# Two-layer graph attention block: score factors and LayerNorm passes kept in PSUM, small work moved between engines, short matmuls added at the start

### Which function is being tuned?

```python
def _gat_heads(x, adj, W, a):
    Wh = jnp.einsum('bnf,hfo->bhno', x, W)
    f1 = jnp.einsum('bhno,ho->bhn', Wh, a[:, :O])
    f2 = jnp.einsum('bhno,ho->bhn', Wh, a[:, O:])
    e = f1[:, :, :, None] + f2[:, :, None, :]
    e = jnp.where(e > 0, e, LEAKY_ALPHA * e)
    e = jnp.where(adj[None, None] > 0, e, NEG_INF)
    attn = jax.nn.softmax(e, axis=-1)
    return jnp.einsum('bhnm,bhmo->bhno', attn, Wh)
h = jax.nn.elu(_gat_heads(x, adj, W_heads, a_heads))          # 4 heads
h = jnp.transpose(h, (0, 2, 1, 3)).reshape(B, N, -1)
out = jax.nn.elu(_gat_heads(h, adj, W_out[None], a_out[None])[:, 0])
ffn = jnp.maximum(out @ w1 + b1, 0.0) @ w2 + b2
y = layernorm(ffn + out) * ln_gamma + ln_beta
return layernorm(x + y)                                       # x: 32 x 256 x 256
```

### What was edited?

- `f_split`, `factors`, `f2_split`, `factors2`: the combined score rows are written into the second half of the PSUM bank that holds the raw ones, and read from there; the two SBUF tiles are gone. The bank is now free after `factors`.
- The LayerNorm passes `scale1`, `add_res`, `stats2` work in place in the PSUM bank of `ffn_out`; only `norm_out` writes SBUF. The bank is now free after `norm_out`.
- `u_split` goes from VectorE to ScalarE (`u_hi`) and GpSimd (`u_lo`); `masks` goes from GpSimd to VectorE; the copy of the two f2 columns goes from VectorE to ScalarE (`f2_twins`).
- `bias_rows` uses other buffers, its load is issued later, and GpSimd does it after `norm(0, 1)` rather than before `xt_lo(2)`.
- `keep_warm`: three 128x256 matmuls on constants after each of the four `a_rows`.
- The orders of all engines and the table of banks are new.

```diff
-            return {"f": f_sp_done, "f2": f2_sp_done, "z2": logits2_done, "t2": pt2_lo_done, "o": o_elu_done,
+                return ln2_out(*at)
+            return {"f": lr_done, "f2": lr2_done, "z2": logits2_done, "t2": pt2_lo_done, "o": o_elu_done,
...
+            def u_lo():
+                pool.wait_ge(u_hi_done, 1)
...
+                for c in range(FC):
+                    for e in range(2):
+                        ins = nc.gpsimd.tensor_tensor(lo[:, c, :, :, e], u_sum[:, c, :, :], hi[:, c, :, :, e],
+                                                      ALU.subtract)
...
-            wheads_lo(1), wheads_lo(2), wheads_lo(3), xt_lo(1), masks(), bias_rows(), xt_lo(2), norm(0, 0), norm(0, 1)
+            wheads_lo(1), wheads_lo(2), wheads_lo(3), u_lo(), xt_lo(1), xt_lo(2), norm(0, 0), norm(0, 1), bias_rows()
...
+            def keep_warm():
+                for _ in range(3):
+                    nc.tensor.matmul(bank[BANK["wh", 0, 0]][:, 0:N], ones_r[:, 0:P], ones_r[:, :], start=True, stop=True)
...
-            a_rows(0), a_rows(1), a_rows(2), a_rows(3), project(0, 0), project(0, 1), project(0, 2), f_rows(0)
-            project(0, 3), f_rows(1), project(1, 0), scores(0, 0), scores(0, 1), scores(0, 2), project(1, 1)
+            a_rows(0), keep_warm(), a_rows(1), keep_warm(), a_rows(2), keep_warm(), a_rows(3), keep_warm()
+            project(0, 0), project(0, 1), project(0, 2), project(0, 3), f_rows(0), project(1, 0), project(1, 1)
+            scores(0, 0), f_rows(1), scores(0, 1), scores(0, 2), project(1, 2), project(1, 3), scores(0, 3), f_rows(2)
...
+            def u_hi():
+                act.wait_ge(u_done, 4)
...
+                        ins = copy(hi[:, c, :, :, e], u_sum[:, c, :, :])
...
+            def f2_twins(g, mc):
+                act.wait_ge(f2_sums_done, NC * g + mc + 1)
+                cols = f2pad[:, g % 2, mc, 0:FCOLS].rearrange("p (j e) -> p j e", e=2)
+                copy(cols[:, :, 1], cols[:, :, 0]).then_inc(f2_cols_done, 1)
...
-                nc.scalar.activation(ln[:, g % 2, c, :], ln[:, g % 2, c, :], ACT.Identity, scale=rs2[:, g, c:c + 1],
+                nc.scalar.activation(ln[:, g % 2, c, :], bank[BANK["r", g, c]][:, 0:O], ACT.Identity, scale=rs2[:, g, c:c + 1],
...
-                else:
-                    dve.wait_ge(lr_done, g)
-                nc.vector.scalar_tensor_tensor(out=f_sp[:, :], in0=f_hi[:, :], scalar=row_w[:, 2:3],
-                                               in1=bank[BANK["f", g]][:, 0:N], op0=ALU.mult,
-                                               op1=ALU.add).then_inc(f_sp_done, 1)
+                ps = bank[BANK["f", g]]
+                nc.vector.scalar_tensor_tensor(out=ps[:, N:2 * N], in0=f_hi[:, :], scalar=row_w[:, 2:3],
+                                               in1=ps[:, 0:N], op0=ALU.mult, op1=ALU.add).then_inc(f_sp_done, 1)
...
-                nc.vector.tensor_scalar(L[:, :], f_sp[:, :], row_w[:, 0:1], row_w[:, 1:2], ALU.mult, ALU.add)
+                f_sp = bank[BANK["f", g]][:, N:2 * N]
+                nc.vector.tensor_scalar(L[:, :], f_sp, row_w[:, 0:1], row_w[:, 1:2], ALU.mult, ALU.add)
                 for h in range(H):
-                    ins = nc.vector.tensor_scalar(R[:, h, :], f_sp[:, :], row_h[:, 1, h:h + 1], row_h[:, 0, h:h + 1],
+                    ins = nc.vector.tensor_scalar(R[:, h, :], f_sp, row_h[:, 1, h:h + 1], row_h[:, 0, h:h + 1],
                                                   ALU.mult, ALU.add)
...
-                dve.wait_ge(f2_sums_done, n + 1)
-                nc.vector.tensor_copy(cols[:, :, 1], cols[:, :, 0]).then_inc(f2_cols_done, 1)
...
-                nc.vector.scalar_tensor_tensor(out=ln[:, g % 2, c, :], in0=ln[:, g % 2, c, :],
+                ps = bank[BANK["r", g, c]]
+                nc.vector.scalar_tensor_tensor(out=ps[:, 0:O], in0=ps[:, 0:O],
                                                scalar=rs1[:, g, c:c + 1], in1=x_buf[:, g, c * O:(c + 1) * O],
```

More of the change, by code:

```diff
@@ L137, in gat_block @@
         u_terms = att[:, :, :, :].rearrange("p s c n -> p (s c) n")
+        b12_hi = rt[0][0:2, 1, :, :].rearrange("p c n -> p (c n)")
         raw_adj = elu_w[:, 0, :].bitcast(I32)
-        raw_b12 = elu_w[0:2, 1, :]
-        b12_hi = elu_w[0:2, 2, :].bitcast(F32R)
+        raw_b12 = raw_a[0:2, late:late + 2 * O]
         bank = [ctx.enter_context(nc.psum_tensor(f"bank{i}", [P, 512], F32)) for i in range(8)]
@@ L252, in _ @@
             sp.wait_ge(u_done, 4)
+            sp.dma_start(raw_b12, b12.partition_broadcast(2)).then_inc(b12_loaded, 16)
             sp.dma_start(a_out_b[:, :], a_out.partition_broadcast(P)).then_inc(ao_loaded, 16)
@@ L300, in xt_lo @@
                                         ALU.subtract).then_inc(xt_lo_pool, 1)
+            def u_lo():
+                pool.wait_ge(u_hi_done, 1)
+                hi, lo = (t[:, :, :].rearrange("p c (h r) -> p c h r", h=H)[:, :, :, 0:4].rearrange(
+                    "p c h (j e) -> p c h j e", e=2) for t in u_in)
+                for c in range(FC):
+                    for e in range(2):
+                        ins = nc.gpsimd.tensor_tensor(lo[:, c, :, :, e], u_sum[:, c, :, :], hi[:, c, :, :, e],
+                                                      ALU.subtract)
+                ins.then_inc(u_made, 1)
             def wout_lo(j):
@@ L311, in w12_lo @@
                 nc.gpsimd.tensor_tensor(part[1], raw_w12, part[0], ALU.subtract).then_inc(w12_lo_done, 1)
[L313 to L316, removed]
             def bias_rows():
@@ L378, in rstd2 @@
                                         ALU.pow).then_inc(rs2_done, 1)
-            wheads_lo(1), wheads_lo(2), wheads_lo(3), xt_lo(1), masks(), bias_rows(), xt_lo(2), norm(0, 0), norm(0, 1)
[L381 to L387, removed]
+            wheads_lo(1), wheads_lo(2), wheads_lo(3), u_lo(), xt_lo(1), xt_lo(2), norm(0, 0), norm(0, 1), bias_rows()
+            norm(0, 2), wout_lo(0), norm(0, 3), xt_lo(3), wout_lo(1), norm(1, 0), h_lo(0, 0), h_lo(0, 1), norm(1, 1)
+            norm(1, 2), h_lo(0, 2), norm(1, 3), h_lo(0, 3), norm(2, 0), w12_lo(), h_lo(1, 0), h_lo(1, 1), residual(0)
+            norm(2, 1), norm(2, 2), norm(2, 3), h_lo(1, 2), h_lo(1, 3), norm(3, 0), norm(3, 1), h_lo(2, 0), h_lo(2, 1)
+            norm(3, 2), h_lo(2, 2), norm(3, 3), residual(1), norm2(0), h_lo(2, 3), h_lo(3, 0), norm2(1), h_lo(3, 1)
+            h_lo(3, 2), o_lo(0), o_lo(1), norm2(2), rstd1(0, 0), residual(2), rstd1(0, 1), rstd1(1, 0), o_lo(2)
+            rstd2(0, 0), rstd2(0, 1), rstd1(1, 1), rstd2(1, 0), residual(3), rstd1(2, 0), rstd2(1, 1), rstd1(2, 1)
+            rstd1(3, 0), rstd1(3, 1), rstd2(2, 0), rstd2(2, 1), rstd2(3, 0), rstd2(3, 1)
         @block.tensor
@@ L556, in _ @@
[L556 to L565, removed]
@@ new lines, in _ @@
+            project(2, 0), transpose(0, 0), scores(1, 0), transpose(0, 1), scores(1, 1), project(2, 1), scores(1, 2)
+            attend(0, 0), transpose(0, 2), project(2, 2), scores(1, 3), attend(0, 1), project(2, 3), scores(2, 0)
+            transpose(0, 3), attend(0, 2), project(3, 0), transpose(1, 0), attend(0, 3), scores(2, 1), f_rows(3)
+            attend(1, 0), transpose(1, 1), project_out(0, 1, 0), project_out(0, 1, 1), transpose(1, 2)
+            project_out(0, 0, 0), attend(1, 1), project_out(0, 0, 1), scores(2, 2), project_out(0, 0, 2)
@@ new lines, in _ @@
+            transpose(1, 3), project_out(0, 1, 2), project_out(0, 1, 3), scores(2, 3), project_out(0, 0, 3)
+            project(3, 1), attend(1, 2), scores(3, 0), transpose(2, 0), attend(1, 3), project(3, 2), attend(2, 0)
+            transpose(2, 1), project_out(1, 1, 0), f2_rows(0), project_out(1, 0, 0), project(3, 3), scores(3, 1)
+            transpose(2, 2), attend(2, 1), project_out(1, 0, 1), project_out(1, 1, 1), scores(3, 2)
+            project_out(1, 0, 2), transpose(2, 3), project_out(1, 1, 2), scores(3, 3), attend(2, 2)
@@ new lines, in _ @@
+            project_out(1, 0, 3), project_out(1, 1, 3), transpose(3, 0), attend(2, 3), transpose(3, 1)
+            project_out(2, 1, 0), f2_rows(1), project_out(2, 0, 0), scores2(0), project_out(2, 1, 1), attend(3, 0)
+            attend(3, 1), project_out(2, 0, 1), transpose(3, 2), project_out(2, 1, 2), project_out(2, 0, 2)
+            scores2(1), transpose(3, 3), attend(3, 2), transpose2(0), project_out(2, 1, 3), project_out(2, 0, 3)
+            attend(3, 3), attend_out(0), transpose2(1), f2_rows(2), project_out(3, 1, 0), project_out(3, 1, 1)
@@ L574, in _ @@
+            attend_out(1), project_out(3, 0, 0), scores2(2), project_out(3, 0, 1), project_out(3, 0, 2)
+            project_out(3, 0, 3), project_out(3, 1, 2), project_out(3, 1, 3), ffn_in(0), f2_rows(3), ffn_in(1)
+            transpose2(2), scores2(3), ffn_out(0, 0), ffn_out(0, 1), attend_out(2), transpose2(3), ffn_out(1, 0)
+            ffn_out(1, 1), attend_out(3), ffn_in(2), ffn_in(3), ffn_out(2, 0), ffn_out(2, 1), ffn_out(3, 0)
+            ffn_out(3, 1)
         @block.scalar
@@ L589, in wheads_hi @@
```

(120 more changed lines are left out.)

50 lines of the change are left out of this document (removed), and 30 rows, old and new, of the table BANK.

### Where does the old version spend its time?

The page is one execution under the profiler, slowest core; times in us unless marked ns, Lnnn a source line. Parts: engine busy times, 40 slices in busy tenths (PEclk is TensorE's granted clock), DMA queues, the critical chain, the costliest instruction groups (busy, mean ns, idle before and its releaser), DMA issues.

```text
span 134.9 us, 2631 instructions; the slowest of 8 cores (132.6 to 135.0 us)
## 1 busy us (share of the span) xinstructions
PE 120.8 (90%) x830; PEld 108.6 (81%) x830; DVE 110.4 (82%) x355; ACT 99.7 (74%) x234; POOL 82.2 (61%) x99
## 2 busy tenths in 40 slices
PE   6999999999999999999999989996999799858600
PEld 6534788888989999999999979996999799858500
DVE  6448939978988858999696978599989898999981
ACT  4351169999999999989999799976897448563310
POOL 5078962166098998284899782767461613756780
PEclk9999999999999999999999999999999999999975
DMA  4996986500200000000000000000000000102113
GB/s 130 146 262 204 302 208 153 156 5 2 78 0 0 5 0 2 0 7 0 0 0 2 5 0 0 0 0 0 5 0 0 2 5 0 39 0 78 39 39 117
DMA packets 3618, 6.71 MB, mean 50 GB/s; under 512 B 403, under 2 KB 1427, under 8 KB 3477
## 3 DMA queue, kind: packets, MB, share of 16 engines
q1 hardware_dynamic: 3604, 6.56, 18.1%
q10 hardware_dynamic: 2, 0.01, 0.0%
HBM read 5.52 MB, written 1.05 MB: 49 GB/s over the span
## 4 chain that ended last, share of the span: by engine, by line
PE 61%; DVE 18%; ACT 11%; issue 6%; POOL 1%; POOLq 0%; DVEq 0%; ACTq 0%
PE bank L405 37%; PE bank L478 6%; PE bank L413 5%; PE bank L452 4%; DVE raw_a L898 3%; PE bank L442 3%; PE bank L547 2%; ACT ht_hi L577 2%; DVE f2pad L903 2%; ACT raw_b L686 2%; ACT elu_w L647 2%; DVE raw_a L1008 2%; ACT att L629 2%; ACT pt_hi L577 1%; DVE raw_a L1000 1%
## 5 line engine op out<-in xcount | busy, mean ns | idle before, releaser
L345 POOL TENSOR_TENSOR ht_lo<-elu_w,ht_hi 128x512 fp32r<-128x512 f32 x15 | 19.4, 1294 | 10.1 <-ACT ht_hi L577 10.0
L331 POOL TENSOR_TENSOR att<-att,inv 128x512 f32<-128x512 f32 x16 | 16.6, 1042 | 12.0 <-DVE inv L868 12.0
L478 PE MATMUL bank<-wo_hi,ht_hi 128*128 128x256 f32 x64 | 18.4, 288 | 0.0
L405 PE MATMUL bank<-pt_hi,proj_hi 128*128 128x256 f32 x64 | 18.3, 286 | 0.0
L405 PE MATMUL bank<-pt_hi,proj_lo 128*128 128x256 f32 x64 | 18.1, 282 | 0.0
L405 PE MATMUL bank<-pt_lo,proj_hi 128*128 128x256 f32 x64 | 18.0, 282 | 0.0
L478 PE MATMUL bank<-wo_hi,ht_lo 128*128 128x256 f32 x64 | 17.9, 279 | 0.0
L478 PE MATMUL bank<-wo_lo,ht_hi 128*128 128x256 f32 x64 | 17.9, 279 | 0.0
L629 ACT ACTIVATE att<-att,negmax 128x256 f32<-128x256 f32 x32 | 16.0, 515 | 0.4 <-DVE negmax L860 0.4
L405 PE MATMUL bank<-wh_hi,xt_hi 128*128 128x512 f32 x32 | 13.9, 436 | 0.0
L577 ACT ACTIVATE proj_hi<-bank 128x512 fp32r<-128x512 f32 x16 | 9.5, 601 | 5.8 <-PE bank L405 5.7
(11 more groups left out here) (140 smaller groups left out, 400.2 us busy)
## 6 DMA issues: line engine op xcount, KB each, us to landing
x_buf<-in_x_t SPq DMA_DIRECT2D x4, 256.0 KB, 7.5
raw_a<-in_w_heads SPq DMA_DIRECT2D x4, 256.0 KB, 5.3
raw_b<-in_w_out SPq DMA_DIRECT2D x1, 1024.0 KB, 6.0
x_buf<-in_x_rows SPq DMA_DIRECT2D x4, 256.0 KB, 6.2
out_y<-raw_a SPq DMA_DIRECT2D x8, 128.0 KB, 1.9
raw_a<-in_w SPq DMA_DIRECT2D x1, 512.0 KB, 6.8
elu_w<-in_adj SPq DMA_DIRECT2D x1, 256.0 KB, 7.0
a_out_b<-in_a_out SPq DMA_DIRECT2D x1, 256.0 KB, 5.4
```

What stands on the lines that cost most here:

```text
L331: nc.gpsimd.tensor_tensor(att[:, s, :, :], att[:, s, :, :], inv[:, s, :].unsqueeze(2).broadcast_to([P, NC, N]), ALU.mult).then_inc(probs_d ...
L345: nc.gpsimd.tensor_tensor(flat(ht[1][:, s, :, :]), elu_w[:, (i - 1) % ELU_SLOTS, :], flat(ht[0][:, s, :, :]), ALU.subtract).then_inc(h_lo_ ...
L405: mm = nc.tensor.matmul(ps, lhs(a, i), rhs(b, i), start=(start and i == 0 and j == 0), stop=(last_stop and i == n - 1 and j == 2))
L478: mm = nc.tensor.matmul(ps[:, 0:O], ht[s][:, slot, oc, mc * P:(mc + 1) * P], wo[t][:, k, :], start=(k == 0 and j == 0), stop=(k == KC - 1 ...
```

### How fast was the old version?

| | before |
|---|---|
| median of 3 runs | 137.43 us |
| profiled execution | 136.96 us, span of its slowest core 135.0 us |
| TensorE matmul busy | 120.8 us (90% of the span) |
| VectorE busy | 110.4 us (82%) |
| ScalarE busy | 99.7 us (74%) |
| GpSimd busy | 82.2 us (61%) |
| chain that ended last | TensorE 61%, VectorE 18%, ScalarE 11%, issue 6% |

### What did the forecast say?

TensorE was taken to set the pace after the opening, with a VectorE LayerNorm tail at the end. Terms 4 - 0.3 + 0.5 + 0.5 = 4.7 us off 137.4 gave 132.7 us, between 129.8 and 135.8.

### Faster or slower?

Change in run time: +2.7%.

| | after | before, same comparison |
|---|---|---|
| median | 140.5 us (4 runs, 140.2 to 141.9) | 137.13 us |
| ratio to before | 1.0266, 95% interval 1.0184 to 1.0348 | |
| span of the profiled execution's slowest core | 140.0 us (the execution took 141.88 us) | 135.0 us |
| TensorE matmul busy | 127.9 us (91%) | 120.8 us (90%) |
| VectorE / ScalarE / GpSimd busy | 107.7 / 100.5 / 79.9 us | 110.4 / 99.7 / 82.2 us |

Ratios leave out single executions that took over 1.5% more than the fastest of the same kernel, or in which the cores of one die were over 1% longer at a lower clock; here that is one of the four before, of 234.98 us (the other three took 136.75 to 137.43 us). The kernel became slower by 2.7%, with an interval wholly above 1, where 3.4% faster was forecast.

The account below looks back on a forecast made before the run.

Parts of the forecast that it names:

- 4 us to gain in the opening: Opening: 2.6 us from shorter R factors of graph 0, plus most of 1.7 us of work lost to the lower clock after that wait.
- 0.7 us elsewhere: Outside the opening: minus 0.3 us for masks on VectorE, 0.5 us for f2 column copies, 0.5 us for the tail.
- I count zero: Opening: twelve short matmuls add 1.4 to 2.9 us but may end the half-speed stretch earlier; net effect priced at zero.
- an earlier rise of the clock and the wait for the u sums: Opening: half-speed stretch, about 1 us lost at 6.8 to 10 us, may end earlier; first scores wait for VectorE's u sums anyway.
- The step of the R factors: Opening: graph 0's four R factors fall from 3.96 to 1.4 us, 2.6 us less, all on the path since TensorE waited 2.4 us.
- the fall of the clock behind it: After the R-factor wait: clock 0.83 over 20 to 30 us costs 1.7 us of work; most comes back without the gap.
- The term of 1.4 us for the four factors: Opening: with source in PSUM and bias rows moved away, graph 0's four R factors were priced at 1.4 us.
- GpSimd's work on the bias rows: Opening: graph 0's R factors take 3.96 us, using SBUF while GpSimd works on bias rows there; graph 1's take 1.37 us.
- The two terms of 0.5 us: Later: 0.5 us from TensorE's 2.4 us wait for f2 column copies, and 0.5 us from a relieved VectorE in the LayerNorm tail.
- Taking those passes through PSUM: LayerNorm tail on VectorE: doing its passes in PSUM was counted as even, no gain or loss.
- The 0.3 us for the masks on VectorE: VectorE: the u split leaves for ScalarE and GpSimd at about equal cost, but masks arrive, counted as minus 0.3 us.
- The way to the other side: Middle: fuller ScalarE makes TensorE wait, longer-held PSUM banks delay last tiles, about 138.5 us; slower by over 2% given 0.05.

### Why was the prediction wrong?

The prediction saw 4 us to gain in the opening and 0.7 us elsewhere, put twelve short matmuls on constants, added to keep TensorE busy, at zero, and forecast 132.7 us; measured were 140.5 us. In what follows a slow-opening core is one whose TensorE runs the broadcasts of a_heads (eight passes) at half clock, in 7.19 us; on a fast-opening core they take 3.8 to 4.1 us. The profiled execution before has four cores of each kind.

**The main cause.** The twelve short matmuls between the four broadcasts of a_heads make the kernel slower, and the rest of the change has no net effect on the time. Without them the changed kernel took 0.9998 times the time before (0.9983 to 1.0013); the kernel before with them alone took 1.0283 times (1.0264 to 1.0301), the whole change 1.0266 times. On a slow-opening core the four groups of three take 0.94, 0.94, 0.94 and 0.81 us, and each broadcast takes 2.0 us between its start and that of the next matmul where it took 1.8 us (7.12 us for four in one block). Sum: 3.6 + 0.9 = 4.5 us, and the first product of the projection moved from 11.72 to 16.23 us, by 4.5 us; the end of the slow-opening cores moved from 133.7 to 134.8 us without the short matmuls to 138.2 to 138.7 us with them (and 140.0 us on one whose clock was lower near the end).

**The step that failed: "I count zero" for the short matmuls.** I had priced them at 1.4 to 2.9 us and let an earlier rise of the clock and the wait for the u sums (sums over the broadcast a_heads that VectorE makes for the score rows) cancel that. They cost 4.5 us at the first product, and neither cancelled it. The clock did not rise earlier: on slow-opening cores it rose at 19.9 to 20.3 us with the short matmuls and at 16.0 to 17.3 us without them. Nor did it stay up: on fast-opening cores it fell at 7.7 to 8.6 us before and at 7.7 to 8.3 us after. Before, the broadcasts were over or all but over by then (8.4 to 8.6 us); after the change two of the four were still to come, and ran at half clock. The timeline of core 3 after the change:

```profile
4.60 1.12 PE L417 MATMUL bank<-raw_b,ones_r 1*128 1x512 f32 x2
...
6.20 1.12 PE L417 MATMUL bank<-raw_b,ones_r 1*128 1x512 f32 x2
...
7.79 2.07 PE L417 MATMUL bank<-raw_b,ones_r 1*128 1x512 f32 x2
9.79 1.01 PE L423 MATMUL bank<-ones_r 128*128 128x256 f32 x3
```

The first two broadcasts take 1.12 us, the third 2.07 us. On such cores the first product moved from 8.3 to 9.6 us to 13.3 to 13.5 us. And the u sums gave no slack to hide in, as they themselves wait for the broadcasts: on core 7 they start at 9.77 us after the change, against 8.52 us before. With the twelve in one block behind the broadcasts the first product moved by only 2.7 us and the kernel by 1.0 us (1.0074 times the time before): there the projection of slow-opening cores found the full clock 1.1 to 2.6 us behind its start, where without them it ran 4.2 to 5.6 us at half clock. So in one block ahead of the projection the short matmuls paid back part of their price, 1.7 of 2.7 us; mixed with one-row matmuls they paid back 0.7 of 4.5 us on slow-opening cores.

**The step of the R factors: true on the core it was read from, not on the ones that set the time.** The prediction took the wait for the four R factors of graph 0, and the fall of the clock behind it, for time on the path of the whole kernel, worth 4 us. It was read on one core, whose factors took 3.96 us. The same trace has four slow-opening cores with the factors at 1.37 to 1.38 us and spans of 134.7 to 134.9 us, against 135.0 us for that core. They had begun the projection 3.4 us later, at 11.7 us, because their broadcasts ran at half clock. Taking the stall away could not bring the time under theirs. Without the short matmuls this is what happened. Two cores that opened like that one ended at 130.5 and 129.8 us, 4.5 and 5.2 us under its 135.0 us, near the 4.7 us of gain that the prediction had added up. Two other fast-opening cores ended at 132.6 and 133.0 us, slow-opening ones at 133.7 to 134.8 us, and the time did not move.

**The term of 1.4 us for the four factors was mis-sized.** Reading from PSUM they take 1.9 us. The timeline of core 0 after the change:

```profile
25.90 1.89 DVE L863 TENSOR_SCALAR R<-bank,row_h 128x256 fp32r<-128x256 f32 x4
```

One takes 0.53 us where it took 0.41 us from SBUF. The Trainium skill, "VectorE: DVE Perf Modes", section "Why PSUM operands drop a tier", has the fast mode for fp32 use both SBUF read ports, which a PSUM operand rules out; the traces agree in direction (median 534 against 406 ns). What PSUM bought is steadiness: all 16 after the change lie between 528 and 539 ns, though on core 7 a subtraction of GpSimd in SBUF (25.41 to 26.72 us) ran beside the first of them; before, on core 3, they lay between 401 and 2660 ns.

**What stalled the factors: GpSimd, but the bias rows only in part.** The prediction put the long factors down to GpSimd's work on the bias rows. This is the longest pass, on core 3 before, and what GpSimd did beside it:

```profile
17.63 2.66 DVE L845 TENSOR_SCALAR R<-f_sp,row_h 128x256 fp32r<-128x256 f32 x1
```

```profile
17.64 1.27 POOL L324 TENSOR_TENSOR b12r<-elu_w 2x512 fp32r<-2x512 f32 x1
18.89 1.25 POOL L299 TENSOR_TENSOR xt_lo<-x_buf,xt_hi 128x512 fp32r<-128x512 f32 x1
```

The first of the two operations is the last one for the bias rows, the second makes a low part of x and has nothing to do with them. On all eight cores before, 31 of the 224 passes that make L and R factors took over 0.43 us; all 31 ran beside an operation of GpSimd and ended 0.14 to 0.16 us behind its end. After the change, with the source in PSUM, 192 of 224 ran beside one, and all took 0.51 to 0.55 us. The Trainium skill, "SBUF — State Buffer", section "Who interferes with whom", describes a port pair that VectorE's two-port modes and GpSimd take in turns, the loser standing still until the other's instruction is over; the traces agree, with the 0.14 to 0.16 us. What the bias rows alone cost no run shows: in the one that moved them (with 22 warm-up matmuls on both sides), the factors were no longer long on either side.

**The two terms of 0.5 us, for TensorE's wait for the f2 columns and for the LayerNorm tail.** The 2.4 us wait for the copies did vanish. On slow-opening cores TensorE's last matmul ended at 125.0 to 125.5 us without the short matmuls, against 126.6 to 127.1 us before. But from there to the end of the span core 0 then took 9.1 us, where core 7 before took 8.0 us: VectorE was 4.94 of 5 us busy at 125 to 130 us, so TensorE's gain met VectorE's queue of LayerNorm passes. Taking those passes through PSUM was even, as forecast (480 against 476 ns for the residual pass), except that the last pass on VectorE takes 0.54 instead of 0.41 us. TensorE also got a new wait of 1.7 us, for the low part of the second layer's output, in place of one of 2.0 us for the low part inside the feed-forward. The 0.3 us for the masks on VectorE was not isolated by a run. With 22 warm-up matmuls on both sides, and comparable executions, the change without the short matmuls was worth 0 to 0.5 us.

**What held.** TensorE sets the pace after the opening and passes on what the opening gives or costs: 4.5 us at the first product became 3.9 us at the last matmul and 3.8 us of span on slow-opening cores. The way to the other side that the prediction named, ScalarE as the new limit and banks held too long, did not occur: with those parts of the change in place and the short matmuls out, the time was that of before.

### What carries over to other kernels?

Read the opening on several cores before pricing it: one core's stall is worth nothing if other cores, with no such stall, end at the same time for another reason. Matmuls added to hold a clock are a sure cost at the clock that is there when they run, and a gain only if the trace shows the clock up behind them; in one block right ahead of the real work they cost 1.0 us here, between matmuls that everything else waits for 3.7 us. Before blaming one piece of another engine's work for a stall, look at which instruction's end the stall ends with. When an engine is full to the end, time won on the engine ahead of it turns into a longer tail.
